# Stack rows interleaved over the partitions, and turned probabilities handed over per head, in a four-layer attention kernel

**Profile.** One profiled execution on the slowest core, in us unless ns is written; L12 is line 12 of the kernel. 1 busy time (PEld: TensorE's weight loads), 2 busy tenths in 40 slices (PEclk: granted clock), 3 DMA queues, 4 the chain that ended last, 5 costly groups with the idle time before them and its releaser, 6 DMA issues. The chain is left out here.

```text
span 4221.6 us, 68373 instructions
## 1 busy us (share of the span) xinstructions
PE 3467.5 (82%) x18628; PEld 1741.0 (41%) x18821; DVE 2559.1 (61%) x7436; ACT 1757.5 (42%) x2506; POOL 1148.2 (27%) x1239
## 2 busy tenths in 40 slices
PE   3999999798289899995995888787349999995797
PEld 1343333344133333433663555555213434435465
DVE  4665666577477777774213776777856656654531
ACT  0454545444034444452213665666515545551111
POOL 3334341000444544420102332321231122101132
PEclk8999999899699999997997998999569999995799
DMA  5543351000434544401007998999044323403143
GB/s 112 81 76 60 63 82 26 21 1 0 92 71 85 88 86 86 81 31 47 0 14 183 284 286 248 279 298 292 9 68 56 41 37 47 55 2 110 50 102 68
DMA packets 211866, 392.80 MB, mean 93 GB/s; under 512 B 24624, under 2 KB 76688, under 8 KB 211360
## 3 DMA queue, kind: packets, MB, share of 16 engines
q1 hardware_dynamic: 168480, 296.09, 34.4%
q10 hardware_dynamic: 36864, 83.90, 5.6%
q0 software_dynamic: 6144, 8.39, 1.2%
HBM read 189.88 MB, written 96.47 MB: 68 GB/s over the span
## 5 line engine op out<-in xcount | busy, mean ns | idle before, releaser
L424 DVE CUSTOM_DVE_ANT_0 A_sums<-A_p_ps,A_bias 128x512 bf16<-128x512 f32 x1536 | 1005.7, 687 | 408.1 <-PE A_p_ps L270 386.8
L497 ACT ACTIVATE A_probs<-A_p_ps 128x1024 f32<-128x1024 f32 x640 | 653.7, 1023 | 618.2 <-PE A_p_ps L289 605.8
L270 PE MATMUL A_p_ps<-A_k_stack,A_q_stack 96*128 96x512 bf16 x1536 | 511.2, 389 | 106.3 <-DVE A_nmax L424 96.1
L284 PE MATMUL A_p_ps<-A_q_stack,A_k_stack 99*128 99x512 bf16 x1536 | 462.4, 382 | 0.1
L299 PE MATMUL A_oT_ps<-A_probs,A_v_aug 128*17 128x512 f32 x3072 | 405.2, 599 | 3.2 <-ACT A_probs L497 2.4
L270 PEld LDWEIGHTS A_p_ps<-A_k_stack,A_q_stack 96*128 96x128 bf16 x1536 | 135.6, 98 | 485.0 <-DVE A_nmax L424 387.4
L990 PE MATMUL A_t_ps<-ident,A_scores 128*128 128x128 f32 x1280 | 209.3, 298 | 118.7 <-DVE A_probsT L1072 103.5
L1082 DVE CUSTOM_DVE_ANT_0 A_scores<-A_qk_ps,A_rel_in 128x384 f32<-128x384 f32 (+3 forms) x512 | 231.9, 485 | 93.4 <-PE A_qk_ps L967 86.9
L289 PE MATMUL A_p_ps<-A_biasT,ident_bf 128*128 128x512 bf16 x910 | 282.9, 381 | 6.8 <-issue 0.4
L1072 DVE COPY A_probsT<-A_t_ps 128x1024 f32<-128x1024 f32 (+3 forms) x256 | 210.5, 822 | 110.2 <-PE A_t_ps L990 101.7
L497 ACT ACTIVATE A_probs<-A_probs 128x1024 f32<-128x1024 f32 x128 | 135.3, 1057 | 314.4 <-DVE A_probs L439 314.4
(11 more groups left out here) (355 smaller groups left out, 5862.6 us busy)
## 6 DMA issues: line engine op xcount, KB each, us to landing
A_k_stack<-A_parts SPq DMA_DIRECT2D x192, 256.0 KB, 8.9
A_q_stack<-A_parts SPq DMA_DIRECT2D x192, 256.0 KB, 9.3
A_rel_dram<-A_rel_out ACTq DMA_DIRECT2D x64, 512.0 KB, 5.6
A_rel_in<-A_rel_dram SPq DMA_DIRECT2D x64, 512.0 KB
A_rel_dram<-A_rel_out ACTq DMA_DIRECT2D x64, 384.0 KB, 6.1
A_rel_in<-A_rel_dram SPq DMA_DIRECT2D x64, 384.0 KB, 5.5
A_ctxT<-in_ctxT SPq DMA_DIRECT2D x32, 512.0 KB, 12.7
A_mask_in<-in_mask SPq DMA_DIRECT2D x64, 256.0 KB, 3.4
```

Of the source, the lines that this page charges most:

```text
L270: nc.tensor.matmul(p1_ps[i % 2][:, :], q_stack[0:KS, a_par, j * GH + i, t * P:(t + 1) * P], k_stack[0:KS, a_par, j * GH + i, :], start=Tru ...
L284: last = nc.tensor.matmul(p2_ps[half][:, i % 2, :], k_stack[:, par, j * GH + i, kb * P:(kb + 1) * P], q_stack[:, par, j * GH + i, :], star ...
L424: nc.vector.tensor_tensor_reduce(out=sums[:, i % NX, :], in0=p1_ps[i % 2][:, :], in1=bias[:, t, :], scale=-1.0, scalar=3.4028235e38, op0=A ...
L497: nc.scalar.activation(dst, src, ACT.Exp).then_inc(exp_done, 1)
```

**Starting point.**

- time, median of three runs: 4222.14 us (4220.96 to 4225.9)
- profiled execution, own time: 4223.41 us
- its span: 4221.6 us
- busy PE / DVE / ACT / POOL, share of the span: 82% / 61% / 42% / 27%
- mean granted TensorE clock: 0.915
- layer 2, first and last matmul on q_stack in its attention: 2269.1 to 2970.1 us

**Reference program.**

```python
q = (jnp.einsum('bsd,ed->bse', query, Wq) + bq).reshape(B, S, H, dh).transpose(0, 2, 1, 3)
...
QEr = jnp.einsum('bhsd,ld->bhsl', q, Er_s)
Srel = _skew(QEr)
QK = jnp.einsum('bhsd,bhtd->bhst', q, k)
attn = (QK + Srel) / math.sqrt(dh)
attn = jnp.where(causal[None, None], attn, -jnp.inf)
attn = jax.nn.softmax(attn, axis=-1)
out = jnp.einsum('bhst,bhtd->bhsd', attn, v)
...
x = x + _L0_xattn_ref(_layernorm(x), ctx_1024, ctx_1024, mask, ...)
x = x + _L0_ffn_ref(_layernorm(x), ...)
...
```

**Patch.** The row of a stack for slot and depth moves from partition slot * 16 + depth to partition depth * 6 + slot, in q_stack and k_stack of all four layers and in er_stack of layer 2. Each DMA then fills 16 partitions that stand six apart; its size, source and number stay. The matmuls contract the same 96 rows in another order. In layer 2, PE signals turned after each head and waits before each head for that head's exponential and for the copy of the same head of the pair before; DVE copies t_ps in two instructions, one for each head, and signals after each.

```diff
             for slot in range(SLOTS):
-                sp.dma_start(stack[slot * HD:(slot + 1) * HD, par, :, :],
+                sp.dma_start(stack[slot:KS:SLOTS, par, :, :],
                              parts[:, which, order[slot], :, :]).then_inc(stack_ready[which], 16)
...
-                    pe.wait_ge(copied, (b * STEPS + v + 1) * 2)
+                    pe.wait_ge(copied, (b * STEPS + v + 1) * GH)
...
-                    pe.wait_ge(exp_done, 2 * before + 2)
-                    if later(before):
-                        pe.wait_ge(copied, before)
                     for i in range(2):
+                        pe.wait_ge(exp_done, 2 * before + i + 1)
+                        if later(2 * before + i - 1):
+                            pe.wait_ge(copied, 2 * before + i - 1)
                         for kb in range(t + 1):
                             last = nc.tensor.transpose(t_ps[:, i, kb, :], scores[(p - TURN_LAG) % NP][:, i, kb * P:(kb + 1) * P],
                                                        ident[:, :])
-                    last.then_inc(turned, 1)
+                        last.then_inc(turned, 1)
...
-                    dve.wait_ge(turned, b * HALVES + u + 1).then_inc(apart_dve, 1)
-                    nc.vector.tensor_copy(probsT[u % NP][:, :, 0:nk, :], t_ps[:, :, 0:nk, :]).then_inc(copied, 1)
+                    for i in range(2):
+                        dve.wait_ge(turned, 2 * (b * HALVES + u) + i + 1).then_inc(apart_dve, 1)
+                        nc.vector.tensor_copy(probsT[u % NP][:, i, 0:nk, :], t_ps[:, i, 0:nk, :]).then_inc(copied, 1)
...
-                        dve.wait_ge(turned, b * HALVES + p - NP + 1)
+                        dve.wait_ge(turned, 2 * (b * HALVES + p - NP + 1))
...
-                sp.dma_start(er_stack[slot * HD:(slot + 1) * HD, :], er_parts[:, K_PARTS[slot], :]).then_inc(er_ready, 16)
+                sp.dma_start(er_stack[slot:KS:SLOTS, :], er_parts[:, K_PARTS[slot], :]).then_inc(er_ready, 16)
```

**Forecast.** Slow stack transfers were taken to hold layer starts, PE the steady masked layers, and mutual PE and DVE waits over t_ps layer 2. Sum: 4222 - 45 (starts) - 65 (layer 2) = 4112 us, range 4055 to 4170.

**After the run.** Run time went down by 2.4%.

The changed kernel takes 4119.0 us (median of four, 4115.9 to 4120.2) against 4221.6 us before; the ratio is 0.9758, with a 95% interval of 0.9741 to 0.9774. That is 102.5 us less.

A forecast was written before the change was run, and what follows sets the result against it.

The forecast's parts named there:

- Starts, 45 us forecast: Four layer starts: spread stacks land in 11 to 14 us, not some 27; about 13 us each, partly hidden, 45 in all.
- Neighbouring target partitions are what is slow: Stack transfers at layer starts: 16 neighbouring target partitions hold them near 115 GB/s; spread out they reach 220 to 280 GB/s.
- Nothing in the steady masked layers: Steady masked layers: PE is busy 425 of 450 us at DMA share 0.42, so faster stacks bring nothing.
- Hand-over in layer 2, 65 us forecast: Layer 2, t_ps: handing over per head shrinks PE's 103.5 and DVE's 101.7 us waits by more than half; 65 us counted.
- Price of 256 more copies, 39 us of DVE: Layer 2: each split pair costs 152 ns more, 39 us of DVE, which is busy 457 of 650 us and can bear it.
- Faster stacks in steady layer 2: Steady layer 2: DMA share 0.95 is close to binding, but faster stacks lower it as the stage shortens; no separate gain given.

**Why the prediction was right.**

The forecast was 4112 us (4055 to 4170), 45 us from the layer starts and 65 us from layer 2; the kernel takes 4119.0 us. The direction and the time hold. The main cause of the 102.5 us is that the stack transfers run at about 220 instead of 115 GB/s: with the rows alone changed the kernel takes 4151.6 us against 4223.8 beside it, about 72 us. The hand-over per head gives the rest: alone it brings 4193.3 us, about 31 us. In what follows, a start is the time from the first stack load of a layer to its first score matmul, and layer 2's spread the time from its first to its last matmul of relative scores, each read from one trace of a kernel. Of the forecast's terms one was met and one was mis-sized.

- **Starts, 45 us forecast: right.** In the changed kernel the starts of the four layers together fell from 202.2 to 156.5 us, 45.7 us. The rate of the transfers in the start of layer 0 went from 111 to 127 GB/s up to 198 to 259, 223 on average, at the low end of the 220 to 280 that was assumed. With the hand-over alone the starts stayed at 203.4 us, so the rows are the cause.
- **Neighbouring target partitions are what is slow: right.** Two partitions apart in place of six gave 4124.4 us and nearly the same rate (mostly 197 to 220 GB/s), so it is not the span. The Trainium skill, page "SBUF — State Buffer", section on the DMA port swizzle, puts four neighbouring partitions, and the four that stand 32 further, behind one port of 27.2 GB/s. By it 16 neighbouring rows reach four ports, an estimate of 109 GB/s. The trace agrees nearly, with 111 to 127. By the same map rows six apart reach thirteen or fourteen ports and rows two apart eight; counting ports gives estimates of 354 to 381 and 218 GB/s. The traces show less for six apart, 198 to 259 with a mean of 223, and about that for two apart, 186 to 253 with a mean of 209. The page's port map fits if the fullest port ends the transfer: it takes two of the 16 rows either way, an estimate of 27.2 x 8 = 218 GB/s. That is how the page's figures fit these runs. Ports themselves don't show in the trace, and another limit that both kernels share would fit as well; no run here separates the two.
- **Nothing in the steady masked layers: right.** Layer 0's score matmuls spread over 642.7 us before and 642.6 after, although the DMA share there fell from 0.42 to 0.27. Layer 3's fell from 642.8 to 636.6, but scattered from 637 to 643 over the other kernels.
- **Hand-over in layer 2, 65 us forecast: mis-sized.** On top of the fast rows it shortens layer 2's spread from 663.1 to 637.2 us, 26 us, and by 22.5 us with the rows as before. The mechanism is the one named. PE's wait for copies within the spread fell from 85.3 to 42.2 us, 43 us. But a fallen wait is not yet a shorter path: the turns of a pair (PE's transposes into the shared buffer), which used to run as one packed sequence of up to eight, now stop between heads, and their busy time rose from 197.9 to 216.0 us. With the same two copies but the waits of the pair it was 202.2, so most of the rise comes with the finer waits. In all, PE's idle time in the spread fell by 45.3 us and its busy time rose by 19.4, which makes the 25.9 measured; as busy and idle time add up to the spread, this is an account of where the time went and no second test. The forecast gave no working for its 65 us; it priced DVE's extra copies, but not what the finer waits cost PE in busy time.
- **Price of 256 more copies, 39 us of DVE: half of it.** By the lengths of single copies a split pair costs 152 ns more. In the traces DVE's busy time on copies within layer 2's spread rose from 200.7 to 218.1 us, 17 us, since the second copy of a pair starts before the first has ended: two copies of 512 elements back to back take 1.29 us, and one of 1024 takes 1.23. With two copies but the waits of the pair the spread grew by 21.8 us: the price is real, and the overlap, 47.7 us, pays it twice over.
- **Faster stacks in steady layer 2: a term of its own that the sum left out.** The forecast took the DMA share of 0.95 as close to binding and let the faster stacks only make room. The rows alone shortened layer 2's spread by 18.2 us, 10.3 in PE's idle time and 7.9 in its busy time, at a mean granted clock of 0.93 in place of 0.92; the DMA share fell to 0.89. With the hand-over alone the share was 0.97 and the spread still 22.5 us shorter, so 0.95 did not bind by itself. By which way the slow stacks cost this time is shown in part. One way is in the trace: q_stack transfers and relative scores stand on one queue, so a transfer that takes long can make the scores late; POOL waits for the scores, masks them, then makes rstd (with which DVE normalizes the rows of a later sequence), DVE waits for rstd, and PE for DVE's next copy (DVE's wait for rstd was 10.1 us before and 2.0 after). It is not the only one: with slow stacks and rstd made earlier, the wait fell from 20.0 to 3.2 us, but PE then waited 9.2 us more for the context load, and layer 2's spread went from 658.8 to 668.4 us; the same edit in the changed kernel gave 642.6 against 637.2, not clear of noise. So the rows are the cause of the 18 us, and how they divide among the waits stays open.

So 26 + 18 = 44 us came in layer 2 where 65 were counted, and the total is close because the starts were sized well and some 13 us more came in small pieces that no run here attributes. That last part is luck. The mean granted clock over layer 2's spread is 0.92 before and after, and PE's busy time there rose, from 541.0 to 552.5 us, so the clock did not make the whole change faster in layer 2.

**What to carry to other kernels.**

Where the DMA engines are busy nine tenths of the time at a rate far below what other transfers of the same trace reach, look at which partitions the transfers fill, and spread the rows if the contraction doesn't care for their order. When two engines wait for each other over one buffer, hand it over in halves, but price the gain as the idle time that goes less the busy time that the finer waits add to the same engine, and take back-to-back instructions by their busy time, not by the sum of their lengths. A late transfer can surface on an engine that never reads its data, by way of what stands behind a wait in that engine's program; before you remove such a wait, ask which load is late next.

**What the runs showed of the hardware.**

- A transfer of 256 KB into 16 neighbouring partitions went at 111 to 127 GB/s, and six of them landed in a median of 8.5 us from issue in the first start; with rows six apart the same six transfers went at 198 to 259 GB/s and landed in 4.7 us. Distances of two and six partitions were nearly alike, 209 and 223 GB/s on average.
- Two independent copies of 128x512 from PSUM back to back cost DVE 1.29 us together, though one copy of that size is 684 to 688 ns long: 60 ns over the single copy of 1024 and not 152.
- At nearly the same DMA share (0.95 before, 0.92 after over layer 2's spread) the engines moved 283 and 301 GB/s in layer 2, and 111 to 127 at nine tenths or more in the first start: the busy share tells how long packets were under way, not how near the engines were to their best rate.
